# Attention on one core: the score products of a step in the order of heads 1, 2, 3, 0, with the wait for the small exponential ahead of head 0 alone

**Profiler page.** How to read it: one execution, slowest core, us unless ns; L and a number is a source line. 1 busy time by engine, 2 the same in 40 slices (tenths; PEclk the granted TensorE clock), 3 DMA queues, 4 the chain that set the end, 5 groups by cost and what they waited for, 6 DMA issues and landing times. The chain is left out here.

```text
span 2107.9 us, 54312 instructions
## 1 busy us (share of the span) xinstructions
PE 1970.0 (93%) x23334; PEld 998.0 (47%) x23334; DVE 1608.8 (76%) x2223; ACT 1628.8 (77%) x1945; POOL 576.9 (27%) x416
## 2 busy tenths in 40 slices
PE   5999999999999589999899999999999999999986
PEld 2655665565565255555433444333443333343335
DVE  7867766766764777877688888888888888888877
ACT  5545644544554677787799999999999999999972
POOL 1643554454455365666200000000000000000008
PEclk9999999999999799999999999999999999999999
DMA  3000010010011255556522222222221222221229
GB/s 104 21 21 21 21 41 21 21 41 21 21 55 37 99 180 168 189 174 136 194 66 73 70 68 59 67 70 68 72 72 55 68 69 52 61 61 45 67 86 322
DMA packets 130222, 166.29 MB, mean 79 GB/s; under 512 B 13632, under 2 KB 101696, under 8 KB 129728
## 3 DMA queue, kind: packets, MB, share of 16 engines
q1 hardware_dynamic: 127952, 160.59, 25.8%
q10 hardware_dynamic: 2032, 2.24, 0.3%
HBM read 91.21 MB, written 71.57 MB: 77 GB/s over the span
## 5 line engine op out<-in xcount | busy, mean ns | idle before, releaser
L1683 ACT ACTIVATE c_probs<-c_ps_b 128x1536 f32<-128x1536 f32 x544 | 857.4, 1576 | 0.0
L1795 PE MATMUL c_ps_o<-c_probs,c_v 128*32 128x256 f32 (+3 forms) x6656 | 582.5, 453 | 3.8 <-DVE c_probs L1715 0.8
L1715 DVE TENSOR_SCALAR c_probs<-c_probs 128x2048 f32<-128x2048 f32 (+2 forms) x415 | 434.1, 1056 | 69.8 <-ACT c_probs L1683 67.9
L1775 PE MATMUL c_ps_a<-c_qk 24*128 24x256 f16 (+2 forms) x2688 | 444.5, 291 | 21.9 <-ACT c_probs L1682 16.6
L1775 PE MATMUL c_ps_b<-c_qk 24*128 24x256 f16 (+2 forms) x8064 | 453.4, 294 | 0.0
L1682 ACT ACTIVATE c_probs<-c_ps_a 128x512 f32<-128x512 f32 x544 | 388.7, 715 | 3.4 <-PE c_ps_b L1775 1.8
L1775 PEld LDWEIGHTS c_ps_a<-c_qk 24*128 24x128 f16 x2688 | 206.1, 92 | 369.7 <-ACT c_probs L1683 188.3
L1942 POOL TENSOR_TENSOR d_prod<-d_prod,d_x 128x1024 f32<-128x1024 f32 x8 | 26.2, 3290 | 1025.5 <-DVE d_prod L1930 1025.5
L1795 PEld LDWEIGHTS c_ps_o<-c_probs,c_v 128*32 128x32 f32 x6656 | 161.7, 108 | 245.8 <-issue 126.6
L258 POOL TENSOR_TENSOR a_hidh<-a_hid,a_hidh 128x512 f16<-128x512 f32 x128 | 170.2, 1348 | 233.6 <-ACT a_hidh L356 229.8
L1775 PEld LDWEIGHTS c_ps_b<-c_qk 24*128 24x128 f16 x8064 | 212.3, 93 | 0.8 <-issue 0.2
(11 more groups left out here) (250 smaller groups left out, 2855.7 us busy)
## 6 DMA issues: line engine op xcount, KB each, us to landing
v_d<-b_val SPq DMA_DIRECT2D x16, 1024.0 KB
c_v<-v_d SPq DMA_DIRECT2D x64, 256.0 KB
rows<-in_x SPq DMA_DIRECT2D x16, 512.0 KB, 4.8
x_d<-rows_out SPq DMA_DIRECT2D x16, 512.0 KB, 3.2
rows<-x_d SPq DMA_DIRECT2D x16, 512.0 KB, 5.0
qc_d<-b_qc SPq DMA_DIRECT2D x16, 512.0 KB
kc_d<-b_kc SPq DMA_DIRECT2D x16, 512.0 KB
gate_d<-rows_out SPq DMA_DIRECT2D x16, 512.0 KB, 3.3
```

The costliest lines, as they stand in the source:

```text
L1683: nc.scalar.activation(probs[:, t % NPROB, PARTS[1]], ps_b[:, t % 2], ACT.Exp, scale=unscale).then_inc(exp_b_done, 1)
L1715: nc.vector.tensor_scalar(tile, tile, P_MAX, P_MIN, ALU.min, ALU.max).then_inc(clip_done, 1)
L1775: mm = nc.tensor.matmul(into, k[rows, hk, kt * P:(kt + 1) * P], tokens[rows, hq], start=(i == 0), stop=(i == len(TERMS) - 1), tile_positio ...
L1795: mm = nc.tensor.matmul(ps_o[j * VW:(j + 1) * VW, column:column + w], v[:, kt, j * VW:(j + 1) * VW], probs[:, step % NPROB, j, at:at + w], ...
```

**Old kernel.**

| | us |
|---|---|
| median of 3 runs | 2111.18 (2110.66 to 2111.86) |
| profiled execution, its time | 2109.88 |
| its span in the trace | 2107.9 |
| TensorE busy | 1970.0 (93%) |
| ScalarE busy | 1628.8 (77%) |
| VectorE busy | 1608.8 (76%) |
| small exponentials, first and last start | 1030.8 and 2033.7 |

**Reference program.**

```python
scores = jnp.einsum('bhqd,bhkd->bhqk', Q, K)
scores = jnp.clip(scores, -80.0, 80.0)
scores = jnp.where(causal, scores, -jnp.inf)
weights = jax.nn.softmax(scores / jnp.sqrt(jnp.float32(d_qk)), axis=-1)
attn = jnp.einsum('bhqk,bhkd->bhqd', weights, V)
```

**Change tried.** Within a pass the heads are issued in the order 1, 2, 3, 0. The wait for `exp_a_done` moves from the head of the step to the first product of head 0; the wait for `exp_b_done` stays at the head of the step. `qk_done` is raised by the last product of the step, which was head 3's and is head 0's.

```diff
                     if t >= 2:
                         pe.wait_ge(exp_b_done, t - 1)
-                    if t >= 1:
-                        pe.wait_ge(exp_a_done, t)
+                    fresh = True
                     for c, kt, at, w, column in steps[t]:
                         for x, n, tokens in queries(q, c, column, w):
                             for i, (hk, hq) in enumerate(TERMS):
-                                for j in range(GH):
+                                for j in (1, 2, 3, 0):
+                                    if fresh and j == 0 and t >= 1:
+                                        pe.wait_ge(exp_a_done, t)
+                                    fresh = fresh and j != 0
                                     rows = slice(VW * j, VW * j + D_QK)
```

**Predicted.** ScalarE was taken to bound the attention stage at 1.833 us a step, losing 7.6 us. Savings of 3.2 us at 32 stalls and 0.3 us in the first steps, together 3.5 us, gave 2107.7 us, range 2105.0 to 2113.5.

**Outcome.** The kernel needs nearly the same time, 0.19% less.

The changed kernel takes 2107.54 us (median of 21 runs, 2105.81 to 2108.71) against 2111.18 us of the kernel before (21 runs): ratio 0.9981, 95% interval 0.9975 to 0.9987. That is 3.6 us less; 3.5 us, to 2107.7 us, were forecast. The profiled execution took 2107.67 us, its span is 2105.7 us. Its span fell by only 2.2 us, as its attention began 1.3 us later than in the execution shown before and the output part behind it took 0.5 us longer, neither of which the change touches; the stage itself shows the difference better.

The account below looks back on a forecast made before the run.

Parts of the forecast that it names:

- 32 stalls: ScalarE's losses where long value products follow a joined step: about 0.155 us each, 5.0 us; the change saves 3.2 us.
- (a): Score step on TensorE: heads 1, 2, 3 of the first pass go ahead of the wait; worth 0.
- (b): Head 0's load waits for the small exponential alone: release 0.07 to 0.10 us sooner in every step that waits.
- (c): The step's last matmul, which releases ScalarE, becomes head 0's: 0.02 us earlier where the wait binds, otherwise 0.
- The first four steps: Start of the attention stage, nothing in hand: 1.9 us lost; three double waits save 0.10 us each, 0.3 us.
- Scattered losses: The rest of ScalarE's lost time in the stage, booked at 0.7 us, with no gain forecast.
- No effect: Rival: head 0's load in mid-step is released as slowly as the old pair of waits; 2110.6 us, chance 0.17.
- Slower: Rival: the split pass costs each waiting step one pass more, 0.21 us; 2114.7 or 2117.9 us, chance 0.11.
- the 0.22: Sign in the profile after: passes of a step further apart than 0.22 us would mean the slower rival holds.
- Faster: Rival: early heads run ahead in all passes, or loads release quicker; all stalls vanish, 2105.6 us, chance 0.10.

Follow-up runs that it names:

- e5: The kernel before without the second half of each joined step's value products, which a joined step hands to the next; 2106.17 us against 2111.69.
- e9: The changed kernel with head 0's third pass (low by high) left out; 2104.62 us against 2111.54 of the kernel before.
- e10: The kernel before with head 0's third pass (low by high) left out; 2112.42 us against 2111.54.
- e6: The changed kernel with two passes of heads 1 to 3 issued ahead of head 0's first product instead of one; 2107.84 us against 2111.69 of the kernel before.
- e1: The kernel before, old order of heads, with the wait for the big exponential dropped; 2108.04 us against 2111.71.
- e7: The kernel before, old order of heads, with its two waits written in the other order; 2107.83 us against 2111.71.
- e2: The kernel before with heads in the order 1, 2, 3, 0 and both waits still at the head of the step; 2111.49 us against 2111.71.
- e3: The changed kernel with head 0's product also waiting for the big exponential; 2110.26 us against 2111.71 of the kernel before.
- the repeat: The changed kernel unaltered, run once more on the chip of three later runs; 2106.88 us against 2111.54 of the kernel before.
- e8: The changed kernel with a joined step's handed-over value products spread over the next two steps, six weight slots; 2105.85 us against 2111.69 of the kernel before.
- e4: The kernel before with a third, long fulfilled wait (qk_done) at the head of each step; 2109.63 us against 2111.69.

**Why the prediction came true, and what in it did not.**

**The bound.** ScalarE at 1.833 us a step, with 32 stalls of about 0.155 us: shown. e5 removes the cause that was named, the long value products, and all 32 stalls with it: of the stage's 5.4 us, 5.0 are theirs, as booked.

**(a) Early heads, 0 us.** The value was right, the reason half wrong. Head 0's own three passes hold the step (e9 against e10). But the prediction also leaned on matmuls starting in program order, which the Trainium skill states ("TensorE: Matmul & The Clock Gate", Part 3). The trace of e6 does not agree: head 0's product starts 0.15 us ahead of three that stand before it in the program. By that rule e6 was expected at 2111 us or more, 3 us or more behind the change; it is 0.3 us behind. What does hold is that nothing behind a waiting load is issued: in the joined step after the change, the second pass of heads 1 to 3 comes at 1210.90 us, just behind head 0's first at 1210.89, though their first pass had started at 1210.40.

**(b) The release, taken at nearly 0.10 us.** It measured 0.09 us (start 0.056 in e1 and e7, 0.055 after the change, 0.145 before), and e1 and e7 show that it is the cause of nearly the whole gain. The single row of step 1 was the right one to go by, and a wait in the middle of a step costs no more.

**(c) The last product, up to 0.02 us.** Nothing by the order alone (e2), 0.03 us with the split and the old release (e3), 0.01 us in the change beside (b): its stalls are 0.01 us shorter than those of e1 and e7.

**The sum.** Stalls: their mean went from 1.988 to 1.883 us, 32 x 0.105 = 3.4 us against 3.2 forecast. The first four steps: the small exponential ends at 1032.74 and at 1041.92 us, 9.18 us against 9.27, a gain of 0.1 where 0.3 was forecast; in the second trace of the change they took 9.29 us, no gain at all. The first three took 2.14 to 2.15 us each, against 2.17, 2.26 and 2.26, so the mechanism worked. But the fourth took 2.74 us against 2.59, and that gave more than half of it back. It runs partly at the lower of TensorE's two clock levels (1.2 and 2.4 GHz), and the clock rose 8.4 us after the stage's start (8.7 in the second trace), where it rose after 8.3. The later it rose in these three, the longer the fourth step: 2.59, 2.74 and 2.85 us. The term took it that the three earlier starts add up and are kept, and left the clock out. The granted clock (last column but two) on either side of the rise, before and after the change:

```profile
1038.00:1039.00 1.00, 1.00 (x8) 0.00 (x0) 1.00 (x2) 1.00 (x2) 0.00 (x0) 0.50 0.00 0
1039.10:1040.00 0.90, 0.90 (x32) 0.61 (x32) 0.57 (x1) 0.30 (x1) 0.00 (x0) 1.00 0.06 18
```

```profile
1039.50:1040.50 1.00, 1.00 (x12) 0.14 (x8) 0.80 (x2) 1.00 (x1) 0.00 (x0) 0.50 0.00 0
1040.60:1041.60 1.00, 1.00 (x32) 0.63 (x28) 1.00 (x1) 0.28 (x1) 0.00 (x0) 1.00 0.00 0
```

Scattered losses, 0.8 us before, which the sum left alone, are 0.2 us in both traces of the change. 0.4 us of the difference was one step, whose small exponential started 2.25 us after the one before it, at 1747.97 us. The value products ahead of it took 1.55 us, the same ones in the changed kernel 1.06:

```profile
1745.60 1.55 PE L1795 MATMUL c_ps_o<-c_probs,c_v 128*32 128x512 f32 x8
```

```profile
1744.52 1.06 PE L1797 MATMUL c_ps_o<-c_probs,c_v 128*32 128x512 f32 x8
```

The trace of e2 has the same step. No other has it, not even those of e5 and e10, which keep the old start; but these two have a loss of 0.2 and of 0.6 us elsewhere. What lies behind such losses stays open, and so whether the change is what removed them. So the stage's 4.0 us are 3.4, 0.1 and 0.6 us within rounding, where 3.2, 0.3 and 0 were forecast. The first two miss by 0.2 us each in opposite directions; the third was left out. That the median met the forecast to 0.1 us is partly luck: the stage gained 0.5 us more than was forecast, and the repeat's median came out 4.7 us lower.

**The rivals.** "No effect" falls with the start of 0.05 us. "Slower": the split adds no pass; head 0's passes lie 0.226 and 0.216 us apart, where it was 0.215. The first is just past the 0.22 that was named as a sign of this rival, but e1, which splits nothing, has the same 0.226 and 0.216. "Faster", all stalls gone, needs other changes (e8, e9).

**What to carry to other kernels.**

Look at how the waits of an instruction are placed before moving work around them: of two semaphores, one may be taken by an instruction of its own, and if that is the one that comes last, its release costs on a tight loop; here exchanging two lines gave nearly all that the reordering gave. Work ahead of a wait is worth only what it takes from the longest chain behind the wait. And count the loss at the engine that bounds, by the ends of its instructions: TensorE's idle time in 544 steps was worth something in 32.

**What the runs showed of the hardware.**

- Score products of different row groups can start out of the order of the program: in e6 head 0's at 1205.41 us ahead of three that stand before it, at 1205.56.
- From the small exponential's end to the first product: 0.055 to 0.056 us if the load waits for that semaphore itself (after, e1, e7), 0.145 with a separate waiting instruction (before), 0.101 when that instruction carries two waits (e4). Of two waits written one after the other, the first stayed with the load and the second got the separate instruction (before, e7).
- ScalarE takes up its next instruction while the last one runs: the same 128x512 exponential is recorded from 0.60 to 1.05 us long (e9) at an unchanged pace of 1.83 us a step.
